# A fused layer's setup: exponentials moved to VectorE, centring ahead of sines, and a new order of the first tiles

### Which function is being tuned?

```python
# 1. diagonal state space kernel: 128 rows h, 64 modes, 16 channels c, 1024 taps l
dt = exp(log_dt);  A = -exp(inv_A_real) + 1j * A_imag;  dtA = A * dt[:, None]
Cc = B * C * (exp(dtA) - 1) / A                      # C is the input x
h = 2 * einsum('chn,hnl->chl', Cc, exp(dtA[:, :, None] * arange(1024))).real
h = concatenate([h, txt], axis=1)                    # 16 x 160 x 1024
# 2. masked dense layer: a 32x32 block of w counts if its mask has any 1
h = h + layernorm(h) @ (w * block_mask).T
# 3. feed-forward layer with low-rank terms, 1024 x 1024
h = h + layernorm(h) @ ffn_w + bias + low_rank(gate, lora_A, lora_B, shared)
```

### Which lines change?

VectorE takes both sets of exponentials (fused forms of one instruction where GpSimd used two). ScalarE's first two centrings stand ahead of the two sines of the parameters, and the statistics of tiles 0 and 1 move behind the last weight tile. Mask sums and block sums run two tiles ahead of the weights. The reciprocal moves behind the last mask product, the first raw turns behind the last modes. The second lot of modes is transposed into `acc[1]`, ahead of the weight tiles 6 and 7, where it used `side[0]` behind them. In the first pass the order of VectorE's builds changes for tiles 2 to 5. The diff without the semaphores' names, the old place of the helper for exponentials, and the bank argument of `mode_transposes`:

```diff
...
@@ -468,7 +457,6 @@
             A = lambda j: par[:, j, 0:N]
 
             def fused(dst, a, scalar, b, op0, op1, w=N):
-
                 then(G.tensor_scalar(par[:, 20, 0:w], a, scalar, None, op0))
                 then(G.tensor_tensor(dst, par[:, 20, 0:w], b, op1))
 
@@ -479,15 +467,11 @@
                 G.tensor_tensor(decay[:, :, :], over_e(modes[:, 3, GR * m:GR * (m + 1)], NE),
                                 over_h(etab[:, 1, :], NE), ALU.mult).then_inc(raw_ok, 1)
 
-            W = lambda j: par[:, j, :]
-
             def whole(dst, src):
                 then(G.tensor_scalar(dst, src, MAGIC, None, ALU.add))
                 then(G.tensor_scalar(dst, dst, MAGIC, None, ALU.subtract))
 
-            pool.wait_ge(par_in, 48)
-            exp_parts(G, then, fused, W(1), XW, W(5), W(6), W(7), pint[:, :])
-            fused(W(8), W(7), 1.0, pint[:, :].bitcast(F32), ALU.add, ALU.mult, XW)
+            pool.wait_ge(exp_ok, 1)
             dt = par[:, 8, N:XW]
             then(G.tensor_scalar(A(10), A(0), dt, None, ALU.mult))
             then(G.tensor_scalar(A(21), A(10), 1.0 / (2 * math.pi), MAGIC, ALU.mult, ALU.add))
@@ -508,16 +492,7 @@
             then(G.tensor_tensor(A(14), A(8), A(8), ALU.mult))
             then(G.tensor_tensor(A(15), A(0), A(0), ALU.mult))
             G.tensor_tensor(A(14), A(14), A(15), ALU.add).then_inc(den_ok, 1)
-            then(G.tensor_scalar(A(9), A(8), dt, -1.0, ALU.mult, ALU.mult))
-            exp_parts(G, then, fused, A(9), N, A(5), A(6), A(7), pint[:, 0:N])
-            tk = pint[:, 0:N].bitcast(F32)
-            then(G.tensor_tensor(A(11), A(7), tk, ALU.mult))
-            fused(A(11), tk, -1.0, A(11), ALU.add, ALU.add)
-
-            pool.wait_ge(k_ev, 1)
-            pool.wait_ge(etab_ok, 1)
-            raw_turns(0)
-
+            pool.wait_ge(expm_ok, 1)
             pool.wait_ge(sin1_ok, 1)
             fused(A(12), A(3), -2.0, A(3), ALU.mult, ALU.mult)
             fused(A(12), A(11), 1.0, A(12), ALU.add, ALU.mult)
@@ -541,6 +516,9 @@
             then(G.tensor_tensor(A(18), b_im, A(15), ALU.mult))
             then(G.tensor_tensor(modes_in[:, 5, 0, :], A(17), A(18), ALU.add))
             G.tensor_copy(modes_in[:, 4:6, 1, :], modes_in[:, 4:6, 0, :]).then_inc(m45_ok, 1)
+            pool.wait_ge(k_ev, 1)
+            pool.wait_ge(etab_ok, 1)
+            raw_turns(0)
             pool.wait_ge(x_in, 16)
 
             pool.wait_ge(msum_ok, KC)
@@ -690,39 +668,38 @@
                     S.activation(kst[q % 2][:, 4 * b:4 * b + 4, :],
                                  side[b][:, :].rearrange("p (h b) -> p h b", b=STEP), ACT.Copy).then_inc(k_ev, 1)
 
-            def modes_out(j0, n, fill, b):
+            def modes_out(j0, n, fill):
                 act.wait_ge(k_ok, fill + 1)
-                S.activation(modes[:, j0:j0 + n, :], (side[0] if b == 0 else acc[1])[:, 0:n * P].rearrange("p (j h) -> p j h", j=n), ACT.Copy)\
+                S.activation(modes[:, j0:j0 + n, :], acc[1][:, 0:n * P].rearrange("p (j h) -> p j h", j=n), ACT.Copy)\
                  .then_inc(k_ev, 1)
 
+            center(0)
+            center(1)
             act.wait_ge(turn1_ok, 1)
             S.activation(par[:, 2, 0:N], par[:, 4, 0:N], ACT.Sin, scale=TWO_PI)
             S.activation(par[:, 3, 0:N], par[:, 4, 0:N], ACT.Sin, scale=TWO_PI / 2).then_inc(sin1_ok, 1)
-            center(0)
-            center(1)
             hi_weight(0)
             center(2)
             hi_weight(1)
-            stats(0)
             center(3)
             hi_weight(2)
-            modes_out(0, 4, 0, 1)
+            modes_out(0, 4, 0)
             center(4)
             hi_weight(3)
             hi_tile1(0)
-            stats(1)
+            center(5)
             hi_tile1(1)
-            center(5)
+            center(6)
             hi_weight(4)
-            center(6)
+            center(7)
             hi_weight(5)
-            center(7)
+            modes_out(4, 2, 1)
             hi_weight(6)
             hi_weight(7)
-            modes_out(4, 2, 1, 0)
-            waves(0, second=False)
+            stats(0)
+            stats(1)
+            waves(0)
             hi_tile1(2)
-            waves(0, first=False)
 
             def low_rank_loads():
                 act.wait_ge(r_ok, NQ)
@@ -866,6 +843,32 @@
             V.tensor_copy(etab[:, :, :], etab_i[:, :, :]).then_inc(etab_ok, 1)
             V.tensor_reduce(rank8[:, :], ident[:, :].rearrange("p (j r) -> p r j", r=R8), AX.X, ALU.add)
 
+            W = lambda j: par[:, j, :]
+
+            def exp_parts(src, k, r, p, two_k):
+
+                then(V.tensor_scalar(k, src, 1.0 / math.log(2.0), MAGIC, ALU.mult, ALU.add))
+                then(V.tensor_scalar(k, k, MAGIC, None, ALU.subtract))
+                then(V.scalar_tensor_tensor(r, k, -LN2_HI, src, ALU.mult, ALU.add))
+                then(V.scalar_tensor_tensor(r, k, -LN2_LO, r, ALU.mult, ALU.add))
+                then(V.tensor_scalar(p, r, 1.0 / math.factorial(7), None, ALU.mult))
+                for n in range(6, 0, -1):
+                    then(V.scalar_tensor_tensor(p, p, 1.0 / math.factorial(n), r, ALU.add, ALU.mult))
+                then(V.tensor_scalar(two_k, k, 127.0, 2.0 ** 23, ALU.add, ALU.mult))
+
+            def exps():
+                dve.wait_ge(par_in, 48)
+                exp_parts(W(1), W(5), W(6), W(7), pint[:, :])
+                V.scalar_tensor_tensor(W(8), W(7), 1.0, pint[:, :].bitcast(F32), ALU.add, ALU.mult).then_inc(exp_ok, 1)
+
+            def exps_less_one():
+                dve.wait_ge(exp_ok, 1)
+                then(V.tensor_scalar(A(9), A(8), par[:, 8, N:XW], -1.0, ALU.mult, ALU.mult))
+                exp_parts(A(9), A(5), A(6), A(7), pint[:, 0:N])
+                tk = pint[:, 0:N].bitcast(F32)
+                then(V.tensor_tensor(A(11), A(7), tk, ALU.mult))
+                V.scalar_tensor_tensor(A(11), tk, -1.0, A(11), ALU.add, ALU.add).then_inc(expm_ok, 1)
+
             def mask_sums(i):
                 dve.wait_ge(m_in[i % NMK], 16 * (i // NMK + 1))
                 V.tensor_reduce(msum[i % 2][:, :], m_nat[i % NMK][:, :].rearrange("p (k j) -> p k j", j=32),
@@ -1007,7 +1010,9 @@
                 factors(q)
                 sums(q)
 
+            exps()
             mask_sums(0)
+            exps_less_one()
             mask_sums(1)
             mask_weight(0)
             mask_sums(2)
@@ -1018,26 +1023,25 @@
             mask_sums(4)
             mask_weight(3)
             lo_weight(1)
-            dve.wait_ge(den_ok, 1)
-            V.reciprocal(A(14), A(14)).then_inc(recip_ok, 1)
             mask_sums(5)
             mask_weight(4)
             lo_weight(2)
+            mask_sums(6)
+            mask_weight(5)
             lo_weight(3)
             lo_tile1(0)
-            mask_sums(6)
-            mask_weight(5)
-            lo_tile1(1)
             mask_sums(7)
             mask_weight(6)
+            lo_tile1(1)
+            mask_weight(7)
+            dve.wait_ge(den_ok, 1)
+            V.reciprocal(A(14), A(14)).then_inc(recip_ok, 1)
             lo_weight(4)
-            mask_weight(7)
+            turns(0)
             lo_weight(5)
+            lo_weight(6)
+            lo_weight(7)
             newton(0)
-            lo_weight(6)
-            newton(1)
-            turns(0)
-            lo_weight(7)
             for g in range(8):
                 c_out(g)
             add_rows1(0)
@@ -1075,18 +1079,26 @@
                                 bq_hi[k % 2][0:NB * R8, cols].bitcast(F32), ALU.subtract).then_inc(bqlo_ok, 1)
 
             for g in range(2, T1):
-                add_rows1(g - 1)
                 if g == 2:
                     tables(0)
+                    newton(1)
+                    add_rows1(1)
+                    factors(0)
                     lo_tile1(3)
-                    build(0)
+                    sums(0)
+                else:
+                    add_rows1(g - 1)
                 if g == 3:
                     factors(1)
                     lo_tile1(4)
                     sums(1)
+                    build(2)
                     turns(1)
-                    build(2)
-                if 3 < g < T1 - 5:
+                if g == 4:
+                    factors(3)
+                    lo_tile1(5)
+                    sums(3)
+                if 4 < g < T1 - 5:
                     first = TAPS[g + 1][0]
                     if first % QB == 0:
                         tables(first // QB)
...
@@ -1273,34 +1285,33 @@
             block_sums(3)
             weight_tile(2)
             pe.wait_ge(m03_ok, 1)
-            mode_transposes(0, 4, 1)
+            mode_transposes(0, 4)
             block_sums(4)
             weight_tile(3)
+            block_sums(5)
             tile_transposes(0)
-            block_sums(5)
+            block_sums(6)
             tile_transposes(1)
             begin(0)
             product1(0, FIRST, (0,))
+            block_sums(7)
             weight_tile(4)
-            block_sums(6)
```

(20 more changed lines are left out.)

### What does the profiler show before the change?

The page is one execution under the profiler, slowest core; times in us unless marked ns, Lnnn a source line. Parts: engine busy times, 40 slices in busy tenths (PEclk is TensorE's granted clock), DMA queues, the critical chain, the costliest instruction groups (busy, mean ns, idle before and its releaser), DMA issues.

```text
span 669.1 us, 8321 instructions
## 1 busy us (share of the span) xinstructions
PE 595.2 (89%) x3182; PEld 513.5 (77%) x3182; DVE 398.8 (60%) x632; ACT 301.1 (45%) x510; POOL 94.4 (14%) x163
## 2 busy tenths in 40 slices
PE   0596997799989899999989966959999999999996
PEld 0585885688778778889965755949889999999995
DVE  4666689699799896632264774324444554644512
ACT  0765346626727634343553864233353453443310
POOL 7881043024133012001100000000000000000000
PEclk9997999999989999999899997979989999999998
DMA  8640113232532635399105753553344445345211
GB/s 323 215 162 0 64 64 94 95 123 66 172 111 64 197 118 158 120 326 309 63 32 109 187 138 72 140 141 98 96 125 123 131 126 144 108 142 142 69 58 63
DMA packets 52516, 85.15 MB, mean 127 GB/s; under 512 B 5131, under 2 KB 38155, under 8 KB 52350
## 3 DMA queue, kind: packets, MB, share of 16 engines
q1 hardware_dynamic: 50270, 80.44, 39.6%
q10 hardware_dynamic: 2208, 4.19, 1.8%
HBM read 42.67 MB, written 31.47 MB: 111 GB/s over the span
## 4 chain that ended last, share of the span: by engine, by line
PE 64%; DVE 15%; ACT 7%; DMA 5%; issue 3%; SPq 3%; POOL 2%; DVEq 0%; ACTq 0%
PE acc L1236 15%; PE acc L1238 15%; PE acc L1237 15%; PE side L1261 3%; PE tp L1213 2%; PE side L1329 2%; PE tp L1238 2%; ACT d_t L643 2%; PE tp L1236 2%; PE tp L1237 2%; DMA h_t<-mid_x 2%; ACT d_t L642 2%; DMA q_t<-d_t 2%; SPq L322 2%; DMA out_dram<-h_t 1%
## 5 line engine op out<-in xcount | busy, mean ns | idle before, releaser
L1236 PE MATMUL acc<-w_hi,d_hi 128*128 128x512 f32 (+1 forms) x640 | 251.2, 393 | 19.7 <-DVE d_lo L885 7.0
L1237 PE MATMUL acc<-w_lo,d_hi 128*128 128x512 f32 (+1 forms) x640 | 242.3, 379 | 0.0
L1238 PE MATMUL acc<-w_hi,d_lo 128*128 128x512 f32 (+1 forms) x640 | 242.3, 379 | 0.0
L1236 PEld LDWEIGHTS acc<-w_hi,d_hi 128*128 128x128 f32 x640 | 124.3, 194 | 40.2 <-issue 11.2
L1238 PEld LDWEIGHTS acc<-w_hi,d_lo 128*128 128x128 f32 x640 | 123.3, 193 | 20.8
L1237 PEld LDWEIGHTS acc<-w_lo,d_hi 128*128 128x128 f32 x640 | 124.1, 194 | 10.8
L908 DVE STREAM_TRANSPOSE dT<-q_t 128x1024 f32<-128x1024 f32 x20 | 45.6, 2280 | 67.2 <-DMA q_t<-d_t 67.2
L642 ACT ACTIVATE d_t<-h_t 128x1024 f32<-128x1024 f32 x40 | 42.4, 1059 | 92.5 <-DMA h_t<-mid_x 86.1
L690 ACT ACTIVATE kst<-side 128x512 f32<-128x512 f32 x32 | 18.8, 597 | 70.2 <-PE side L1261 70.1
L557 POOL TENSOR_TENSOR ltmp<-c_im,lead 128x1024 f32<-128x1024 f32 x12 | 23.8, 1983 | 167.0 <-DVE left L1003 167.0
L643 ACT ACTIVATE d_t<-h_t,sc 128x1024 f32<-128x1024 f32 x40 | 46.1, 1152 | 1.3
(11 more groups left out here) (175 smaller groups left out, 811.3 us busy)
## 6 DMA issues: line engine op xcount, KB each, us to landing
q_t<-d_t SPq DMA_DIRECT2D x80, 128.0 KB, 3.5
out_dram<-h_t SPq DMA_DIRECT2D x20, 512.0 KB, 2.7
taps<-kst SPq DMA_DIRECT2D x16, 512.0 KB, 3.4
h_t<-taps SPq DMA_DIRECT2D x16, 512.0 KB, 3.3
mid_x<-h_t SPq DMA_DIRECT2D x16, 512.0 KB, 2.8
h_t<-mid_x SPq DMA_DIRECT2D x16, 512.0 KB, 4.1
m_nat<-in_L_attn_mask_dram SPq DMA_DIRECT2D x8, 512.0 KB, 7.3
w_nat<-in_L_attn_weight_dram SPq DMA_DIRECT2D x8, 512.0 KB, 6.7
```

The source lines that it names most:

```text
L1236: mm(dst, l_hi, r_hi, start=start, stop=False)
L1237: mm(dst, l_hi, r_lo, start=False, stop=False)
L1238: return mm(dst, l_lo, r_hi, start=False, stop=stop)
```

### What were the times without the change?

| what | us |
|---|---|
| median of three runs | 671.24 |
| the profiled execution, its time and its span | 670.92 and 669.1 |
| TensorE matmul busy, share | 595.2, 89% |
| VectorE, ScalarE, GpSimd busy | 398.8, 301.1, 94.4 |
| TensorE busy in 50 to 60 us, 110 to 120 us, 120 to 130 us | 4.74, 6.24, 7.31 |
| first transposes of a weight tile start; first product of the text | 20.39; 37.82 |
| GpSimd's exponentials: first 3.78 to 13.0, second 24.37 to 34.2 | |
| GpSimd's first raw turns (L477, L479), VectorE's first wrapping (L942 to L944) | 34.31 to 38.4, 55.36 to 58.0 |
| ScalarE's second set of waves, L667 and L661 | 110.42 to 120.67 |
| TensorE's waits before the products at 115.01 and 130.99 | 3.76, 3.68 |

### What was predicted before the run?

TensorE was taken to pace the kernel behind 131 us. With the third product near 75.4 us instead of 77.1 and tile 5's low part near 128 instead of 131, the span loses 3 us: 668.4 us, range 664.5 to 672.5.

### What happened to the run time?

New time over old: 1.0041, so close to no change.

The kernel became slower: 672.87 us (median, 672.04 to 674.76) against 670.37 us for the kernel before on the same chip; the ratio is 1.0041, interval 1.0022 to 1.0060. The profiled execution took 674.76 us, the slowest of its series, with a span of 672.9 us, so its distance to the profile before (3.8 us of span) is a little more than that of the medians (2.5 us).

What follows compares the result with a forecast made beforehand.

Steps and rivals of the forecast that it cites:

- row of waits: Head: last mask product, reciprocal about 39.4 us, GpSimd's last modes 6.7 us, raw turns 4.1, wrapping 2.6, three low parts.
- the slower case: Head: a reciprocal after 44 us moves the head back by more than is won; about 673 us, chance 0.16.
- The early start: Head: with VectorE doing the exponentials and the centring first, first centred tile at 16.5 us instead of 20.4.
- the old place of the late mode transposes: Head: TensorE, after waiting twice, passes this place, 59.28 us before the change, only about 1 us early.
- the first direct tiles: Stretch from 100 to 131 us: the low part of tile 5 ends near 128 us instead of 131.
- TensorE paces the kernel behind 131 us: Behind 131 us: same code, TensorE sets the pace, so the shift found there, 3 us, carries to the end.
- Wrapping the second turns behind the build: From 105.01 us: the 4.1 us wrapping no longer delays the build; TensorE's wait of 3.76 us there goes.
- those waves: ScalarE's second waves, from 110.42 us for 10.3 us, start at about 113.6 and end near 124.

### Why was the prediction wrong?

**The main cause.** The change put one reciprocal of 0.55 us, on VectorE, behind the last mask product, and a long row of work up to 80 us hangs on that reciprocal. With the reciprocal alone put back to its old place and all else of the change kept, the kernel took 663.56 us, 9.3 us less than the changed kernel's 672.87 and 1.1% less than the kernel before. GpSimd's wait for it fell from 20.07 to 2.83 us, and the third product of the first pass (tile 2) started at 69.98 us instead of 80.23.

**What was right.** The prediction named this row of waits: last mask product, reciprocal, GpSimd's last modes, raw turns, wrapping, three low parts of the weight, with two waits of TensorE. It also gave the slower case for it: about 673 us if the reciprocal came after 44 us. The early start was right too: the first centred tile was ready at 15.7 us (16.5 forecast). VectorE's 13 instructions for the first exponentials took from 3.73 to 6.96 us, where GpSimd had needed 3.78 to 13.0.

**The step that failed: when that row starts, and how long it is.** The prediction put the reciprocal at 39.4 us and the third product at 75.4, 1.7 us earlier than before. In between, TensorE was to pass the old place of the late mode transposes (59.28 us before the change) about 1 us early, at 58.3. Measured were 42.14 us for the reciprocal and 80.23 for the third product, 3.1 us later than before, and TensorE's first matmul behind that old place came at 64.84 us, 5.6 us late:

```profile
64.84 0.39 PE L1248 MATMUL acc<-w_hi,d_hi 128*128 128x512 f32 x1
```

| step | forecast us | measured us |
|---|---|---|
| reciprocal starts | 39.4 | 42.14 |
| GpSimd's last modes | 6.7 | 6.7 |
| the raw turns | 4.1 | 4.1 |
| the wrapping | 2.6 | 3.7 |
| the reciprocal itself, and from the wrapping to the old place | 5.5 | 8.2 |
| from the old place to the third product | 17.1 | 15.4 |
| third product starts | 75.4 | 80.23 |

(The forecasts of the fifth and the sixth line are what the prediction's other numbers leave.) The two largest errors are the start and the path behind the wrapping. The prediction ended the row with three low parts. But TensorE then still had the eight transposes of weight tile 7 and twelve matmuls of tile 1's product to do, from 58.66 to 64.84 us; before the change it had done the same work by 54.0 us, ahead of its wait. The last line but one gives 1.7 us of that error back: before the change TensorE's slower matmuls behind its wait fell into that stretch, in the changed kernel ahead of it (the granted clock was 0.50 from 58.6 to 64 us in both, and 1.00 from 64 to 80).

Two things stand ahead of the last block sum, and so of the late reciprocal. VectorE waited 1.94 us for a mask tile from memory at 28.4 us, and TensorE ran ten of the first twelve matmuls of the text's first product 0.43 us apart (five before the change), where later ones are 0.23 apart. How much each of them makes of the 2.7 us is not shown, as the prediction gives no working for its 39.4. Part of it is this one execution: where only the wrapping of the second turns was put back ahead of the build, the head's code being the same, the granted clock from 28 to 41 us was 1.00 instead of 0.53, the reciprocal came at 41.55 us and the third product at 78.84, still 1.7 us later than before the change.

Behind the reciprocal stand the 4.13 us in which TensorE waited for the modes and the 3.44 us for the low part of weight tile 5. Each was followed by matmuls 0.43 us apart again (granted clock 0.60 from 49.5 to 53.6 us and 0.50 from 58.6 to 64), and the eight transposes of weight tile 7 took 1.94 us where the eight of weight tile 5 had taken 1.04. The prediction's sum has no term for this. The wrapping took longer while GpSimd's copies of the input ran, which had moved next to it: 3.7 us, against 2.7 us before the change and with the reciprocal put back, where it ran clear of them. With the wrapping moved behind the last low parts, and the reciprocal still late, the second of these waits went and the kernel took 669.04 us; so the part of the row that goes through VectorE's list costs 3.8 us at the end.

**The bound of the slower case was off too.** The slower case was set at a reciprocal after 44 us. It came at 42.14, and the kernel was slower all the same. In the changed kernel's trace the third product starts 38.1 us behind the reciprocal, and 37.3 us in that with the second turns' wrapping put back. By an estimate from these, the reciprocal had to come by 39.0 to 39.8 us for the third product to start no later than before, and even at the forecast 39.4 us nothing would have been won there.

**The second failed step: that TensorE paces the kernel behind 131 us.** The prediction carried the start of tile 5's product, forecast 3 us early, to the end. That start was 2.05 us late, so the first direct tiles gave back 1.1 of the 3.1 us lost before them, near the 1.3 us that the forecast had for that stretch alone; this term was sized about right. But the profiled execution ended 3.8 us late (2.5 us by the medians). VectorE, which builds the taps, was 5.1 us late there (its row update of tile 4 at 137.07 us instead of 131.97), and from there to 245 us TensorE's products wait for VectorE's low parts: before the change at 177.10, 192.89, 225.96 and 241.17 us, for 1.27 to 2.22 us each. At 244 us VectorE's row update is still 3.35 us late. The changed kernel and the four kernels that undo or move one thing in it took 110.66 to 110.73 us each from the row update of tile 4 to that one (112.45 before the change), whereas from the start of tile 5's product to it they took 113.94 to 114.76 us: the row update, not that product, tells what is carried on. The line of before, then lines of VectorE's timeline in the changed kernel that show where it fell behind (in brackets the idle time before):

```profile
131.97 1.27 DVE L935 SCALAR_TENSOR_TENSOR h_t<-acc,sc,h_t 128x1024 f32<-128x1024 f32 x1
```

```profile
114.51 1.23 DVE L1006 TENSOR_TENSOR left<-left,ltmp 128x1024 f32<-128x1024 f32 x1 [1.93 <-POOL ltmp L535]
...
131.03 1.97 DVE L902 TENSOR_TENSOR d_lo<-tp,d_hi 128x512 fp32r<-128x512 f32 x2 [5.02 <-ACT d_hi L602]
...
137.07 1.27 DVE L938 SCALAR_TENSOR_TENSOR h_t<-acc,sc,h_t 128x1024 f32<-128x1024 f32 x1
```

Wrapping the second turns behind the build, as forecast, cut TensorE's wait before the products of the taps built there (from 3.76 to 1.57 us, where the forecast had it gone), but it made VectorE wait twice, the second time for ScalarE, whose second decays had been pushed from 111.71 to 119.99 us. The forecast had seen those waves move, and judged the move by TensorE alone. With this second wrapping alone put back ahead of the build, the kernel took 670.98 us, 1.9 us less than the changed kernel and as long as the kernel before within the noise. So the order is a second, smaller cost: about 2 us, against the 9.3 us of the late reciprocal.

**What does not carry the result.** Moving the statistics behind the last weight tile adds 6.7 us to ScalarE's list (61.14 to 67.8 us) in front of the waves. With them alone put back the kernel took 671.42 us, 1.5 us less than the changed kernel, and the third product still started at 80.04 us. TensorE's timeline in the changed kernel shows no wait from 58.66 us to that product, so its own list behind the reciprocal's row set the start; the chain through the statistics and the waves ended at 80.05 us, close to it but not what held it.

### What carries over to other kernels?

Before an instruction that others wait for is moved down a list, write out all that hangs on it, engine by engine, and add up the row from the time at which the instruction could run at the latest; here 0.55 us of work, moved 17 us down, cost 9.3 us. The row does not end at the last wait: what the engine that waits still has to do behind it counts too (here 6.2 us on TensorE). What frees an engine early (GpSimd reached the reciprocal 18 us sooner) is worth nothing until its next input comes sooner too. And a wait that one engine is spared has to be followed on the engine that sets the pace of the next stretch: what TensorE's products wait for there says which one that is.

### What did the runs show of the hardware that had not been expected?

**GpSimd can be kept out by a row of VectorE's instructions.** One multiplication on GpSimd took 1.96 us at 95.03, and 6.22 us while VectorE ran its build (timeline of GpSimd, then of VectorE, changed kernel):

```profile
95.03 1.96 POOL L535 TENSOR_TENSOR ltmp<-c_im,lead 128x1024 f32<-128x1024 f32 x1 [34.84 <-DVE left L1006]
...
108.19 6.22 POOL L535 TENSOR_TENSOR ltmp<-c_im,lead 128x1024 f32<-128x1024 f32 x1 [4.19 <-DVE left L1006]
```

```profile
107.96 1.22 DVE L982 TENSOR_TENSOR right<-wave 128x1024 f32<-128x1024 f32 x1
...
111.36 1.23 DVE L1003 TENSOR_TENSOR right<-right,rtmp 128x1024 f32<-128x1024 f32 x1
```

It ended at 114.41 us, 1.8 us after VectorE's last instruction of that row (112.59), about the time that it takes alone: it seems to have stood still through four instructions in a row. With the reciprocal put back, and with the first wrapping moved, it took 6.21 us at this place. But with ScalarE's statistics put back among the first weight tiles, though it came at the same moment of that row (0.2 us behind its first instruction), it took 2.81 us and VectorE's second instruction 2.98 instead of 1.22 (GpSimd, then VectorE):

```profile
107.13 2.81 POOL L535 TENSOR_TENSOR ltmp<-c_im,lead 128x1024 f32<-128x1024 f32 x1 [7.17 <-DVE left L1006]
```

```profile
108.05 2.98 DVE L982 TENSOR_TENSOR rtmp<-wave 128x1024 f32<-128x1024 f32 x1
```

In the kernel before it overlapped the wrapping instead and took 2.27 us, and there too VectorE's instruction was the longer one (2.86 us). The Trainium skill, page "SBUF — State Buffer", section "SBUF: two separate sides", says that VectorE with two SBUF inputs and a GpSimd instruction that reads SBUF share a port pair that one instruction holds to its end while the other blocks; the traces agree. They show besides that GpSimd got no turn between VectorE's instructions in three executions and got one in a fourth; what decides it is not shown.

**A function ahead of the sines cost a table load.** With the centring first, ScalarE's first load (at 0.75 us) was no longer the sines' own, and a second one of 1.28 us stands at 18.00 us in front of them. The Trainium skill, page "ScalarE activation tables: per-element evaluation and per-set limits", section "What a function is on this engine", puts a load of 1283 ns between two functions of different sets; the trace agrees. It delayed GpSimd's next step to 19.86 us (a wait of 1.43 us), all of it inside the time in which GpSimd later waited for the reciprocal.
